# A fused attention and expert kernel: another order in the prologue, and both normalisations applied by VectorE instead of GpSimd

### What does this kernel compute?

```python
def _layernorm(x, g, b):
    mu = jnp.mean(x, axis=-1, keepdims=True)
    var = jnp.mean(jnp.square(x - mu), axis=-1, keepdims=True)
    return (x - mu) * jax.lax.rsqrt(var + EPS) * g + b
Qn = _layernorm(Q, ln1_g, ln1_b)
Kn = _layernorm(K, ln1_g, ln1_b)
Vn = _layernorm(V, ln1_g, ln1_b)
q = _split_heads(Qn @ wq, B, Nq)
k = _split_heads(Kn @ wk, B, Nk)
v = _split_heads(Vn @ wv, B, Nk)
qn = _l2norm(q)
kn = _l2norm(k)
attn = jnp.einsum('bhqk,bhkd->bhqd', jnp.einsum('bhqd,bhkd->bhqk', qn, kn), v)
x = Q + out @ wo + bo                      # out: attn with its heads joined
xn = _layernorm(x, ln2_g, ln2_b)
h = jax.nn.gelu(xn @ w1 + b1, approximate=False)
return x + h @ w2 + b2
...
logits = jnp.einsum('bsh,eh->bse', x, Wg)  # then top 256 of 2048 tokens for each of 8 experts
```

### What was edited?

Each context tile gets a semaphore of its own, and its statistics no longer wait for the rows g and b. All three normalisations (context, queries, second norm) are applied by VectorE in two three-input passes, (x - mean) * g and then * deviation + b. The eight raw weight pieces get eight slots instead of four. Copies of values (V) and of folded products (m) out of PSUM move from VectorE to ScalarE. Keys are split into the product (K) and its normalisation (k), with other PSUM banks, and the order is new; later rows are loaded after wq.

```diff
-RAW_RING = 4
+RAW_RING = 8
-    out = [("P", i) for i in range(4)] + [("t", i) for i in range(3)] + [("P", i) for i in range(4, 8)]
-    out += [("c", 0), ("K", 0)] + [("P", i) for i in range(8, 12)]
-    out += [("K", 1), ("V", 0), ("X", 0), ("V", 1), ("K", 2), ("V", 2)]
-    out += [("A", 0, 0), ("N", 0, 1), ("Q", 0, 1), ("B", 0, 0), ("C", 0, 0)]
+FRONT = ("P0 P1 P2 P3 t0 t1 t2 c0 K0 K1 P4 P5 P6 P7 k0 V0 X0 V1 K2 k1 P8 P9 P10 P11 A0 N1 Q1 V2 k2 B0 C0 b0 "
+         "m0 m1 D0 E0 A1 N2 W0 W1 r0 r1 W2 W3 B1 ... f3 n0 W10 W11 W12 W13 W14 W15 G3 w2 w3 w4 w5 a0 r2 r3")
...
-            for i in range(3):
-                pool.wait_ge(ctx_norm, i + 1)
-                ch(pool.tensor_tensor(ctx_t[i], ctx_t[i], g1r, ALU.mult))
-                ch.wait()
-                pool.tensor_tensor(ctx_t[i], ctx_t[i], b1r, ALU.add).then_inc(ctx_aff, 1)
-            def norm_affine(c, j):
-                pool.wait_ge(normed, 4 * c + j + 1)
-                ch(pool.tensor_tensor(xh, xh, g1r, ALU.mult))
-                ch.wait()
-                pool.tensor_tensor(xh, xh, b1r, ALU.add).then_inc(xh_ready, 1)
...
-                TS(xh, xin[:, j, :], mv[:, j, 0:1], stat[:, 2, j:j + 1], ALU.subtract,
-                   ALU.mult).then_inc(normed, 1)
+                ch(STT(xh, xin[:, j, :], mv[:, j, 0:1], g1r, ALU.subtract, ALU.mult))
+                ch.wait()
+                STT(xh, xh, stat[:, 2, j:j + 1], b1r, ALU.mult, ALU.add).then_inc(xh_ready, 1)
...
-                TS(xn[:, :], x1, mv2[:, 0:1], stat[:, 7, 0:1], ALU.subtract, ALU.mult).then_inc(xn_norm, 1)
+                ch(STT(xn[:, :], x1, mv2[:, 0:1], g2r, ALU.subtract, ALU.mult))
+                ch.wait()
+                STT(xn[:, :], xn[:, :], stat[:, 7, 0:1], b2r, ALU.mult, ALU.add).then_inc(xn_ready, 1)
...
             for i in range(3):
-                TS(ctx_t[i], ctx_t[i], mv[:, i, 0:1], stat[:, 0, i:i + 1], ALU.subtract, ALU.mult).then_inc(ctx_norm, 1)
+                ch(STT(ctx_t[i], ctx_t[i], mv[:, i, 0:1], g1r, ALU.subtract, ALU.mult))
+            v.wait_ge(s_crow, 1)
+            ch.wait()
+            for i in range(3):
+                STT(ctx_t[i], ctx_t[i], stat[:, 0, i:i + 1], b1r, ALU.mult, ALU.add).then_inc(ctx_aff, 1)
...
+                elif name == "V":
                     for h in range(2):
                         act.wait_ge(pe_kv, KV[name, i, h] + 1)
+                        if i < 2:
+                            act.activation(vctx[i][:, n], src, ACT.Copy, scale=QK_BACK).then_inc(v_free, 1)
```

More of the change, by code:

```diff
@@ L321, in walk @@
                 yield from PLAN[g][p]
-    AUX_ORDER = [e for e in PRO if e[0] in AUX] + [e for e in walk() if e[0] in AUX]
+    AUX_ORDER = [e for e in PRO if e[0] in AUX and e[0] != "k"] + [e for e in walk() if e[0] in AUX]
     U = {e: n for n, e in enumerate(AUX_ORDER)}
@@ L412, in build @@
         wo_raw = ARENA[:, 4096:8192].rearrange("p (k n) -> p k n", k=CT)
-        raw = [ARENA[:, 4096 + i * 1024:5120 + i * 1024] for i in range(RAW_RING)]
+        raw = [ARENA[:, i * 1024:(i + 1) * 1024] for i in range(RAW_RING)]
         xin = sb("xin", [P, 4, D])
@@ L533, in build @@
         s_const = sem("consts_loaded")
-        s_ctx = sem("ctx_loaded")
+        s_rows = sem("rows_loaded")
+        s_ctx = [sem(f"ctx_loaded{i}") for i in range(3)]
         s_ctxz = sem("ctx_zeroed")
@@ L551, in build @@
         s_crow = sem("const_rows")
-        ctx_norm = sem("ctx_normed")
+        v_free = sem("values_out")
+        m_free = sem("products_out")
         ctx_aff = sem("ctx_affine")
@@ L556, in build @@
         x_used = sem("x_used")
-        normed = sem("normed")
         q_made = sem("q_made")
@@ L670, in raw_down, with kv_list @@
             return mraw[n % 2][:, 1024:2048].rearrange("p (f n) -> p f n", f=2)
-        def kv_list():
+        def kv_list(k_at="K"):
             out = []
@@ L676, in kv_list @@
                 i = i[-1]
-                if name == "c":
-                    out += [(name, 0), (name, 1), (name, 2)]
+                if name in "Kk":
+                    name = "K" if name == k_at else ""
                 if name in ("K", "V"):
                     out += [(name, i, 0), (name, i, 1)]
-                elif name in ("t", "m", "W"):
+                elif name in ("t", "m", "W", "c"):
                     out.append((name, i))
@@ L685, in build, with kv_view @@
         KV = {e: n for n, e in enumerate(kv_list())}
-        def kv_at(e):
-            return KV[e] % 4 if e[0] not in ("m", "W") else KV[e] % (4 if e[0] == "W" and e[1] >= 10 else 2)
+        KV_BANK = {("c", 0): ("pa", 0), **{("t", i): ("py", i) for i in range(3)}, **{("m", i): ("py", i % 2) for i in range(4)},
+                   **{("W", i): ("py", i % (4 if i >= 10 else 2)) for i in range(B * CT)}}
+        for name, i, bank in (("K", 0, ("py", 0)), ("K", 1, ("py", 2)), ("V", 0, ("ph", 0)), ("V", 1, ("pa", 0)),
+                              ("K", 2, ("py", 0)), ("V", 2, ("py", 2))):
+            KV_BANK.update({(name, i, h): (bank[0], bank[1] + h) for h in range(2)})
+        def kv_view(e):
+            name, q = KV_BANK[e]
+            return {"ph": ph, "pa": pa, "py": py}[name][:, q, :]
         BEFORE, user = {}, {}
         for name, *i in PRO:
-            es = {"c": [("c", n) for n in range(3)], "K": [("K", i[0], h) for h in range(2)],
+            es = {"K": [("K", i[0], h) for h in range(2)],
                   "V": [("V", i[0], h) for h in range(2)]}.get(name, [(name, *i)])
@@ L695, in build @@
                 if e in KV or e in U:
-                    at = ("py", kv_at(e)) if e in KV else PRO_BANK[name]
+                    at = KV_BANK[e] if e in KV else PRO_BANK[name]
                     BEFORE[e] = user.get(at)
                     user[at] = e
-        KV_ACT = {e: n for n, e in enumerate(e for e in kv_list() if e[0] in ("t", "K", "W"))}
+        KD, VF, MF = ({e: n for n, e in enumerate(e for e in kv_list("k") if e[0] in names)} for names in ("tcKW", "V", "m"))
+        KV_ACT = {e: n for n, e in enumerate(e for e in kv_list("k") if e[0] in ("t", "K", "W"))}
         def row0(c, j):
@@ L767, in _ @@
                 sp.dma_start(dst, src).then_inc(s_ln1, 16)
[L768 to L777, removed]
+            for i in range(K):
+                load_piece(i)
+            for dst, src in rest[6:]:
+                sp.dma_start(dst, src).then_inc(s_const, 16)
+            for i in range(K, KV_PIECES):
+                load_piece(i)
+            for j in range(4):
+                load_x(0, j)
+            for i in range(KV_PIECES, Q_PIECES):
+                load_piece(i)
+            for dst, src in rest[2:6]:
+                sp.dma_start(dst, src).then_inc(s_rows, 16)
+            sp.wait_ge(raw_lo, KV_PIECES)
             sp.dma_start(wo_raw, t["L0_xattn_wo"].rearrange("(c p) n -> p c n", p=P)).then_inc(s_wo, 16)
@@ L862, in _ @@
             turn_x(1, 0)
-            sp.wait_ge(kv_done, KV["W", B * CT - 1] + 1)
+            sp.wait_ge(kv_done, KD["W", B * CT - 1] + 1)
             for part in ends:
@@ L955, in x1_affine @@
                 a = acc[c % 2][:, j, :]
+                if c == 0 and j == 0:
+                    pool.wait_ge(s_crow, 2)
                 pool.wait_ge(x_used, 4 * c + j + 1)
                 pool.tensor_tensor(a, a, tb2r, ALU.add).then_inc(acc_ready, 1)
[L958 to L961, removed]
             def widen(b):
@@ L1028, in event @@
             def event(name, *i):
-                if name == "N":
-                    norm_affine(*i)
-                elif name == "pre":
+                if name == "pre":
                     gated_bias(*i)
@@ L1040, in event @@
                     widen(*i)
-            pool.wait_ge(s_crow, 2)
-            norm_affine(0, 0)
+            pool.wait_ge(s_rows, 16 * 4)
             add_bo(0, 0)
@@ L1074, in kv_piece @@
                     act.activation(knT[:, 0, :, i * P:(i + 1) * P],
-                                   py[:, kv_at((name, i)), :].rearrange("p (k n) -> p k n", k=K),
+                                   kv_view((name, i)).rearrange("p (k n) -> p k n", k=K),
                                    ACT.Copy).then_inc(act_kv, 1)
-                elif name == "K":
+                elif name == "k":
+                    for h in range(2):
+                        act.wait_ge(pe_kv, KV["K", i, h] + 1)
+                        if i or h:
+                            act.wait_ge(kv_sq, 2 * i + h)
+                        act.activation(xn[:, :], kv_view(("K", i, h)), ACT.Square).then_inc(act_kv, 1)
+                elif name == "V":
@@ L1078, in kv_piece @@
                     for h in range(2):
                         act.wait_ge(pe_kv, KV[name, i, h] + 1)
-                        if i or h:
-                            act.wait_ge(kv_sq, 2 * i + h)
-                        act.activation(xn[:, :], py[:, KV[name, i, h] % 4, :], ACT.Square).then_inc(act_kv, 1)
+                        n = slice(h * 512, (h + 1) * 512)
```

(101 more changed lines are left out.)

27 lines of the change are left out of this document (12 added, 15 removed).

### Where does the old version spend its time?

One profiled execution on the slowest core, in us unless ns is written; L12 is line 12 of the kernel. 1 busy time (PEld: TensorE's weight loads), 2 busy tenths in 40 slices (PEclk: granted clock), 3 DMA queues, 4 the chain that ended last, 5 costly groups with the idle time before them and its releaser, 6 DMA issues.

```text
span 1867.0 us, 25607 instructions
## 1 busy us (share of the span) xinstructions
PE 1774.1 (95%) x9460; PEld 872.7 (47%) x9460; DVE 1260.4 (68%) x2959; ACT 678.4 (36%) x1033; POOL 424.1 (23%) x319
## 2 busy tenths in 40 slices
PE   4777999999999999999999999999999999999997
PEld 2343444444444444444444444666665444444443
DVE  7778786876867767867888777787654454544442
ACT  3113332233222332332222255544644444444442
POOL 3213231322322313232223101212122030303021
PEclk9889999999999999999999999999999999999998
DMA  6203342332333423423322358455682454555541
GB/s 207 90 12 91 91 108 68 74 68 57 68 74 102 80 68 57 74 51 74 74 60 52 72 165 246 130 157 157 185 187 87 128 147 133 144 130 147 126 128 23
DMA packets 283993, 195.59 MB, mean 105 GB/s; under 512 B 191378, under 2 KB 238114, under 8 KB 283614
## 3 DMA queue, kind: packets, MB, share of 16 engines
q1 hardware_dynamic: 276702, 177.18, 36.2%
q0 software_dynamic: 7168, 16.78, 4.7%
HBM read 120.52 MB, written 27.26 MB: 79 GB/s over the span
## 4 chain that ended last, share of the span: by engine, by line
PE 73%; DVE 19%; ACT 3%; issue 2%; DMA 1%; POOL 1%; SPq 0%; POOLq 0%; ACTq 0%; DVEq 0%
PE ph L1773 29%; PE py L1808 29%; PE pa L1773 12%; DVE sb_hreg L1601 2%; DVE sb_nwt L1224 1%; DVE sb_wp L1366 1%; DVE sb_nwt L1222 1%; DVE sb_qreg L1262 1%; DVE sb_nwt L1226 1%; DVE sb_nwt L1253 1%; PE py L1773 1%; PE pa L1905 1%; DVE sb_wp L1360 1%; DVE sb_w L1237 1%; ACT sb_sq L1100 1%
## 5 line engine op out<-in xcount | busy, mean ns | idle before, releaser
L1808 PE MATMUL py<-sb_w,sb_hreg 128*128 128x512 f16 x2412 | 558.0, 380 | 13.2 <-DVE sb_hreg L1601 13.1
L1773 PE MATMUL ph<-sb_arena,sb_w 128*128 128x512 f16 (+1 forms) x2664 | 560.6, 361 | 1.6 <-DVE sb_wp L1713 1.6
L1601 DVE SCALAR_TENSOR_TENSOR sb_hreg<-sb_hreg 128x512 f16<-128x512 f32 (+1 forms) x304 | 218.8, 720 | 378.8 <-ACT sb_hreg L1162 377.9
L1773 PEld LDWEIGHTS ph<-sb_arena,sb_w 128*128 128x128 f16 x2664 | 259.0, 98 | 270.5 <-DVE sb_wp L1713 1.8
L1808 PEld LDWEIGHTS py<-sb_w,sb_hreg 128*128 128x128 f16 x2412 | 233.2, 98 | 289.8 <-DVE sb_hreg L1601 19.2
L1157 ACT ACTIVATE sb_hreg<-ph,sb_b1m 128x256 f32<-128x256 f32 (+1 forms) x176 | 100.4, 570 | 365.5 <-PE ph L1773 365.4
L1153 ACT ACTIVATE sb_hreg<-ph,sb_b1d 128x512 f32<-128x512 f32 x128 | 87.4, 683 | 271.8 <-PE ph L1773 271.6
L1773 PE MATMUL pa<-sb_wq_wp,sb_xT 128*128 128x512 f16 x768 | 174.8, 384 | 9.5 <-DVE sb_xT L1247 6.2
L1162 ACT ACTIVATE sb_hreg<-sb_hreg 128x512 f16<-128x512 f32 (+1 forms) x304 | 170.9, 562 | 9.7
L1007 POOL DMA_INDIRECT out_dram<-sb_arena,sb_rows_out x32 | 52.3, 1634 | 468.9 <-DVE sb_arena L1623 461.9
L1773 PE MATMUL pa<-sb_wq_wp,sb_qreg 128*128 128x512 f16 x672 | 149.6, 379 | 1.5 <-DMA sb_qreg<-sb_wp 1.2
(11 more groups left out here) (260 smaller groups left out, 1818.7 us busy)
## 6 DMA issues: line engine op xcount, KB each, us to landing
sb_wp<-in_L_ffn_W_dram SPq DMA_DIRECT2D x150, 512.0 KB, 4.5
sb_xin<-in_x_dram SPq DMA_DIRECT2D x32, 256.0 KB, 2.7
out_dram<-sb_arena SPq DMA_DIRECT2D x32, 256.0 KB, 2.2
z_scratch<-sb_z SPq DMA_DIRECT2D x29, 256.0 KB, 2.2
sb_z<-in_L_xattn_w_dram SPq DMA_DIRECT2D x12, 256.0 KB, 3.4
sb_rows<-in_L_ffn_b_dram SPq DMA_DIRECT2D x11, 256.0 KB, 5.4
sb_arena<-in_L_xattn_wk_dram SPq DMA_DIRECT2D x4, 512.0 KB, 8.4
sb_arena<-in_L_xattn_wv_dram SPq DMA_DIRECT2D x4, 512.0 KB, 4.0
```

Source lines behind the costliest of these rows:

```text
L1601: STT(hT[:, i, 1, 0:N], gf[:, i, 0:N], HS, hT[:, i, 0, 0:N], ALU.mult, ALU.subtract).then_inc(h_split, 1)
L1773: x = mm(out, lhs(a, k), rhs(b, k), start=(k == 0 and i == 0), stop=(k == n - 1 and i == 2))
L1808: x = mm(py[:, q, :], hT[:, s % 2, a, j * P:(j + 1) * P], w_of(b), start=(s == 0 and i == 0), stop=(s == FT - 1 and i == 2))
```

### How fast was the old version?

| | |
|---|---|
| time, median of 3 runs | 1868.13 us (1867.27 to 1868.13) |
| the profiled execution: time, its span | 1868.91 us, 1867.0 us |
| busy share of the span: TensorE, VectorE, ScalarE, GpSimd | 95%, 68%, 36%, 23% |
| TensorE busy, 0 to 200 us of the span | 143.5 us (sum of the stretches) |
| TensorE's first product of keys | 29.03 us |
| first product of queries | 74.24 us |

### What happened to the run time?

Run time went down by 1.3%.

The kernel after takes 1841.93 us (1840.96 to 1844.58, 4 runs) beside 1867.7 us before on the same chip: 25.8 us by the medians; the ratio is 0.9865, interval 0.9848 to 0.9882, thus 22 to 28 us. The profiled execution has a span of 1842.9 us, 24.1 us shorter than the one before.

A forecast was written before the change was run, and what follows sets the result against it. TensorE was taken to bound the dense phases, and its waits for VectorE and GpSimd the prologue. 17 us won by the first query product, less 8 us, plus about 5 us returned, left 14 to 15 us: 1854 us, range 1845 to 1862.

The forecast's parts named there:

- the gain lies in the prologue: Whole kernel: TensorE, busy 397.13 of 400 us, leaves little in the dense phases; the prologue's waits can shrink, 14 to 15 us.
- The front: Prologue to first query product: keys start near 20 us instead of 29, that product near 57 instead of 74; 17 us won.
- some is given back: Until the first dense phase: nine normalisations cost VectorE 8 us more; fewer folded-product copies and less GpSimd slowing return about 5 us.
- one lump of VectorE's time: Until the first dense phase: nine normalisations at about 0.9 us more each, 8 us on a nearly full VectorE.
- the dense phases stay as they are: Dense phases: VectorE's extra 1.8 us per tile is roughly what GpSimd's silence gains it; it is busy 296.61 of 400 us.

### Why was the prediction right in its direction and too small?

**The main cause.** Until the first dense phase TensorE mostly waits for VectorE, and the change takes waits and slow passes of VectorE off that path. Most of it is the new order of events together with the copies of values and folded products on ScalarE: with all normalisations given back to GpSimd, the kernel still won 18.1 us of 25.2 us (25.2 us is the ratio of the whole change applied to the kernel before beside the experiments, 1869.48 us). The normalisations on VectorE are the rest, 7 us; put into the kernel before alone they won 5.2 us. The new order alone, with its PSUM banks, weight slots, semaphores and order of loading, won 10.5 us, and the copies alone 3.0 us.

**The sum.** The forecast was 1854 us, 14 us won: 17 us by the first query product, less 2 to 3 us on the way to the first dense phase. In the profiled executions 24.1 us are won: 19.7 us by the first query product, nothing lost from there to the first product of the hidden layer, 5.1 us more up to chunk 1's first query product, and 0.6 us lost in the rest.

**That the gain lies in the prologue: right.** From chunk 1's first query product to the end the profiled executions take 1676.7 us before and 1677.3 us after.

**The front: right in its mechanism, 3 us too small.** Keys were put near 20 us and start at 19.17 us instead of 29.03 us; the first query product was put near 57 us and starts at 54.51 us instead of 74.24 us, so 19.7 us are won there and not 17 us. The prediction laid the earlier keys to GpSimd's slow hand-over of the context and to statistics that are done before the rows g and b land. Each is about half: with all normalisations given back to GpSimd and the rest of the change kept, VectorE normalises the first context tile at 9.60 us instead of 14.13 us and keys start at 23.88 us. Moving the context's normalisation back to VectorE from there wins 5.2 us of the kernel's time. The rest of the front's gain is an unbroken run of TensorE from keys to values, and it needs the copies on ScalarE: with them back on VectorE, VectorE idled 3.65 us for the products it had to copy, everything behind it in its list came later, TensorE waited 5.96 us ahead of the last product of values, and the kernel lost 12 us, more than the 8.7 us of the copies. The prediction had counted the copies of values as 5 us of VectorE's time, and not as a place in its list where it waits.

**The step that failed: "some is given back", 2 to 3 us net by the first dense phase.** From the first query product to the first product of the hidden layer the kernel takes 98.88 us before and 99.02 us after, so nothing is lost net. The extra passes have their price: alone in the old order, that stretch grows from 98.88 us to 101.73 us (1.15 us of which are slower query products). In the changed kernel, however, giving queries' normalisation and second norm back to GpSimd makes it 101.60 us in the profiled execution: there the extra passes cost less than the waits for GpSimd (TensorE waits 4.18 us for GpSimd's first second-norm tile in it, and 0.36 us for VectorE's in the changed kernel). The zero also holds a term that the prediction lacked, TensorE's clock: the first 24 query products, which lie on the chain of waits before, take 7.03 us there (granted clock 0.77 from 74.0 to 81.3 us) and 5.34 us after (1.00 from 54.5 to 59.9 us). Without these 1.7 us the stretch would have grown by about 1.8 us (an estimate from these numbers), near the forecast. How the zero divides among the passes, the waits and the clock is not settled.

**The term that was missing, and the largest: the seam.** Between the first product of the hidden layer and chunk 1's first query product lie 17.15 us before and 12.05 us after, 5.1 us that the prediction did not have. Before, GpSimd applied the query normalisation of chunk 1 just while VectorE split four weight pieces; these took 5.7 us for 2.5 us, the hidden layer's first split came late, and TensorE waited 3.94 us and ran slow after it. With this one entry of the list moved ahead of the last six folded weights in the kernel before, and nothing else changed, the stretch was 10.41 us and the kernel won 5.0 us; the stretch ahead of the hidden layer grew by 1.9 us for it. With the entry left in its place and the normalisations on VectorE instead, TensorE waited 1.30 us there and the stretch was 13.32 us, so the old place costs this much only together with GpSimd's passes. The prediction read the prologue only to the first query product and booked the rest as one lump of VectorE's time; a wait that ends a stretch must be looked up where it stands. That the changed kernel has 12.05 us here, and not 10.41 us, is its clock: the 24 products of the hidden layer take 7.03 us in it (granted clock 0.75 from 153 to 161 us), and 5.34 us in the other. TensorE's timeline at both ends of this stretch, before and then after:

```profile
173.12 5.34 PE L1773 MATMUL ph<-sb_arena,sb_w 128*128 128x512 f16 x24 [1.62 <-DVE sb_wp L1713]
...
190.27 5.34 PE L1773 MATMUL pa<-sb_wq_wp,sb_xT 128*128 128x512 f16 x24
```

```profile
153.53 7.03 PE L1778 MATMUL ph<-sb_arena,sb_w 128*128 128x512 f16 x24 [1.46 <-DVE sb_wp L1714]
...
165.58 5.34 PE L1778 MATMUL pa<-sb_wq_wp,sb_xT 128*128 128x512 f16 x24
```

**That the dense phases stay as they are: right.** The prediction said that VectorE gains there by GpSimd's silence about what its extra passes cost, and had no row for the gain. Over 800 us of them VectorE is busy 613.70 us before and 613.79 us after. By the rows below, of before and then after from 200 to 1000 us (busy time and mean of one, then idle time), two passes of 739 and 752 ns replace one of 606 ns in the query norm, and two of 752 ns one of 545 ns in the second norm; over 26 and 25 tiles that adds 47 us. The hidden layer's split falls from 865 to 697 ns (17 us over 100), the low parts of the queries from 1207 to 679 ns (13 us), a small step of the head norms from 541 to 174 ns (9 us), and smaller groups give the rest. It is GpSimd's work that makes the difference, and not the order: with the normalisations alone moved, in the old order, the two largest groups take 697 and 679 ns too; with the new order alone they take 859 and 1241 ns.

```profile
L1601 DVE SCALAR_TENSOR_TENSOR sb_hreg<-sb_hreg 128x512 f16<-128x512 f32 x100 | 86.5, 865 | 66.4 <-ACT sb_hreg L1162 65.9
...
L1360 DVE TENSOR_TENSOR sb_wp<-sb_qb_xh,sb_wp 128x512 f16<-128x512 f32 x25 | 30.2, 1207 | 13.0 <-ACT sb_wp L1117 12.2
...
L1327 DVE SCALAR_TENSOR_TENSOR sb_qb_xh<-pa,sb_qb_xh 128x512 f32<-128x512 f32 x25 | 17.2, 688 | 12.4 <-PE pa L1773 12.4
...
L1318 DVE TENSOR_SCALAR sb_qb_xh<-sb_xin,sb_mv,sb_stat 128x512 f32<-128x512 f32 x26 | 15.8, 606 | 0.0
...
L1354 DVE TENSOR_SCALAR sb_xn<-sb_qb_xh,sb_mv,sb_stat 128x512 f32<-128x512 f32 x25 | 13.6, 545 | 0.9
L1259 DVE TENSOR_SCALAR sb_nwt<-sb_nwt 128x16 f32<-128x16 f32 x25 | 13.5, 541 | 0.9
```

```profile
L1616 DVE SCALAR_TENSOR_TENSOR sb_hreg<-sb_hreg 128x512 f16<-128x512 f32 x100 | 69.7, 697 | 61.0 <-ACT sb_hreg L1172 60.0
...
L1330 DVE SCALAR_TENSOR_TENSOR sb_qb_xh<-sb_qb_xh,sb_stat,sb_rows 128x512 f32<-128x512 f32 x26 | 19.5, 752 | 0.9
L1328 DVE SCALAR_TENSOR_TENSOR sb_qb_xh<-sb_xin,sb_mv,sb_rows 128x512 f32<-128x512 f32 x26 | 19.2, 739 | 0.0
L1367 DVE SCALAR_TENSOR_TENSOR sb_xn<-sb_qb_xh,sb_mv,sb_rows 128x512 f32<-128x512 f32 x25 | 18.8, 752 | 0.9
...
L1369 DVE SCALAR_TENSOR_TENSOR sb_xn<-sb_xn,sb_stat,sb_rows 128x512 f32<-128x512 f32 x25 | 18.8, 752 | 0.9
...
L1338 DVE SCALAR_TENSOR_TENSOR sb_qb_xh<-pa,sb_qb_xh 128x512 f32<-128x512 f32 x25 | 17.2, 689 | 29.3 <-PE pa L1778 29.3
...
L1375 DVE TENSOR_TENSOR sb_wp<-sb_qb_xh,sb_wp 128x512 f16<-128x512 f32 x25 | 17.0, 679 | 0.0
...
L1269 DVE TENSOR_SCALAR sb_nwt<-sb_nwt 128x16 f32<-128x16 f32 x25 | 4.4, 174 | 0.9
```

The group that adds a product in PSUM to a tensor in SBUF (L1327 before, L1338 after), and so has only one input in SBUF, stays at 688 to 689 ns; the hidden layer's split and the queries' low parts have both inputs in SBUF. The Trainium skill says, in "SBUF — State Buffer", section "Who interferes with whom", that a VectorE instruction with two SBUF inputs contends with a GpSimd instruction that reads SBUF, and one with at most one such input, outside the two-port modes, does not. These three groups agree.

**What stays open.** What the queries' and the second norm on VectorE add in the changed kernel is 1.7 us by the ratios, inside their intervals. The eight weight slots, the PSUM banks, the context semaphores and the later loading of rows were not tried apart from the order.

### What carries over to other kernels?

Where engines walk fixed lists, a wait in the list of the fullest engine delays all that stands behind it (here 3.65 us of standing still became 5.96 us of TensorE's): give the operation that must wait for TensorE to an engine with slack, and value it by the wait and not by its own duration. What it is worth depends on the list around it: the same copies won 3.0 us in the old order and 12 us in the changed kernel. Before work moves from GpSimd to VectorE, sum over the groups of VectorE that run beside it what its silence gives back; here the return covered all 47 us of added passes. Look for the one transition where GpSimd's work falls on a chain that TensorE is about to need: moving a single list entry in the kernel before won 5.0 us, a fifth of what the whole change wins.

### What did the runs show of the hardware?

Where the dense phases begin in the kernel before, beside three operations of GpSimd (1.50 to 1.71 us each, 4.8 us in all), VectorE's split of a 128x512 piece, with both tensors in SBUF, took 1.75 us instead of 0.68 us. Four splits in a row lost 3.2 us by it.

The wait at the seam cost TensorE twice. After the 3.94 us of standing still the granted clock (the value after the five engines' busy times, in this stretch of the kernel before) was 0.51, about the lower of its two levels (1.2 and 2.4 GHz):

```profile
182.00:188.00 6.00, 5.61 (x14) 2.06 (x15) 2.14 (x4) 0.33 (x1) 0.00 (x0) 0.51 1.08 332
```

Twelve products took 5.30 us there, and 2.76 us with the one list entry moved, where the wait was gone. With the copies of values and folded products back on VectorE, 24 products behind a wait of 5.96 us took 7.20 us and not 5.35 us.
